# Four score banks and two job banks in PSUM, maxima one step sooner, and another order of small work in the expert stage

## The edit

The 6 PSUM banks that scores and jobs share are split 4 and 2 instead of 3 and 3. A score half then reuses the bank of the half four before it, and a job that of the job two before it. The 32 maxima of a group are laid out in a window of 13 steps that begins and ends one step sooner; the projection of a later group's queries and one transpose of values move to an earlier step too. At the start only one maximum, not two, stands ahead of the first shift. In the expert stage, batch 1's `zt`, `lt`, `ltr`, `cwt` and `pick` stand behind more expert products in the queues of TensorE, ScalarE and VectorE.

```diff
@@ -61,13 +61,13 @@
 GMAX = GT * MC
 QRING = 3
 PRING = 4
-SRING = 3
-JRING = 3
+SRING = 4
+JRING = 2
 LAG = 2
 ALONE = NS - KT
 SPLIT_AT = 3 * KT
 LIFT = 22.0
-MAX_END = 8
+MAX_END = 7
 PRE = KT - 1 - MAX_END
 EARLY = 10
 VSPLIT = [(0, 7), (7, KT)]
@@ -97,12 +97,12 @@
         if r + 1 < R:
             at(r + 1, 2, "otr", r)
         if r + 2 < R:
-            at(r, 6, "q", r + 2)
+            at(r, 5, "q", r + 2)
     for m in range(NK):
         at(1, (1, 4, 8, 11)[m], "t", m)
         at(2, (0, 1, 3, 4)[m], "kv", m)
     for u in range(2):
-        at(3, (5, 8)[u], "v", u)
+        at(3, (3, 8)[u], "v", u)
 
     at(0, 3, "ff2", 0)
     at(0, 7, "ff2", 1)
@@ -630,27 +630,29 @@
                 gelus(4, 0)
                 evacuate_late("pick", 0, 3)
                 gelus(4, 1)
-                evacuate_late("zt", 1)
                 gelus(5, 0)
                 gelus(5, 1)
-                evacuate_late("lt", 1)
+                evacuate_late("zt", 1)
                 gelus(6, 0)
                 gelus(6, 1)
+                evacuate_late("lt", 1)
                 gelus(7, 0)
                 gelus(7, 1)
                 evacuate_late("ltr", 1)
                 gelus(8, 0)
                 gelus(8, 1)
+                gelus(9, 0)
+                gelus(9, 1)
                 evacuate_late("cwt", 1)
-                gelus(9, 0)
+                gelus(10, 0)
                 evacuate_late("pick", 1, 0)
-                gelus(9, 1)
+                gelus(10, 1)
                 evacuate_late("pick", 1, 1)
-                gelus(10, 0)
+                gelus(11, 0)
                 evacuate_late("pick", 1, 2)
-                gelus(10, 1)
+                gelus(11, 1)
                 evacuate_late("pick", 1, 3)
-                for q in range(11, NQ):
+                for q in range(12, NQ):
                     gelus(q, 0)
                     gelus(q, 1)
 
@@ -1091,14 +1093,14 @@
                 dve.wait_ge(shift_mm, 2)
                 dve.wait_ge(ql_zeroed, 1)
                 dve.tensor_copy(first_shift(1), PS[0:1, 1, :]).then_inc(shift_in, 32)
-                for job, n in FIRST[:2]:
+                for job, n in FIRST[:1]:
                     evacuate(job, n)
                 dve.wait_ge(q_mm, 2)
                 low_queries(PS[:, Q_BANKS[1], :], 1, q_lo)
                 low_probabilities(0)
                 for u in range(2):
                     low_values(PS[:, V_BANKS[u], :], 0, u, v_lo)
-                for job, n in FIRST[2:]:
+                for job, n in FIRST[1:]:
                     evacuate(job, n)
                 for s in range(NS):
                     if s + 1 < NS:
@@ -1139,16 +1141,16 @@
                 for part in (2, 3, 4):
                     norm_tokens(1, part)
                 weighted(2)
-                evacuate_late("zt", 1)
                 low_hidden(4)
                 low_second(4)
                 low_hidden(5)
                 weighted(3)
                 low_second(5)
-                evacuate_late("ltr", 1)
+                evacuate_late("zt", 1)
                 low_hidden(6)
                 weighted(4)
                 low_second(6)
+                evacuate_late("ltr", 1)
                 low_hidden(7)
                 weighted(5)
                 low_second(7)
@@ -1267,9 +1269,9 @@
                     else:
 
                         pe.wait_ge(premax_read, GMAX // 2 - 1)
-                        if n == 1:
+                        if n == 0:
                             pe.wait_ge(ff_act, 2 * NB)
-                        if n == JRING - 1:
+                        else:
                             pe.wait_ge(q_lo, 2)
                     if kind == "max":
                         r, m = job[1:]
@@ -1466,11 +1468,11 @@
                     ahead(0, u)
                 for u in range(2):
                     turn_values(PS[:, V_BANKS[u], :], u).then_inc(v_mm, 1)
-                for job, n in FIRST[2:3]:
+                for job, n in FIRST[1:2]:
                     side(job, n)
                 for u in range(2):
                     ahead(1, u)
-                for job, n in FIRST[3:]:
+                for job, n in FIRST[2:]:
                     side(job, n)
                 for s in range(NS):
                     jobs = JOBS[s]
@@ -1506,14 +1508,18 @@
                 expert_out(3)
                 expert_in(5, 0)
                 expert_in(5, 1)
+                expert_out(4)
                 side_late("zt", 1)
-                expert_out(4)
                 expert_in(6, 0)
-                side_late("lt", 1)
-                side_late("ltr", 1)
                 expert_in(6, 1)
                 expert_out(5)
+                side_late("lt", 1)
                 for q in range(6, NQ):
+                    if q + 1 < NQ:
+                        expert_in(q + 1, 0)
+                        expert_in(q + 1, 1)
+                    if q == 6:
+                        side_late("ltr", 1)
                     if q == 9:
                         side_late("pick", 1, 0)
                         side_late("pick", 1, 1)
@@ -1521,12 +1527,9 @@
                     if q == 10:
                         side_late("pick", 1, 2)
                         side_late("pick", 1, 3)
-                    if q + 1 < NQ:
-                        expert_in(q + 1, 0)
-                        expert_in(q + 1, 1)
+                    expert_out(q)
                     if q == 8:
                         side_late("cwt", 1)
-                    expert_out(q)
                 side_late("outt", 1)
 
 
```

## The program it belongs to

```python
xn = layer_norm(x, ln_g, ln_b);  cn = layer_norm(context, cln_g, cln_b)
q = heads(xn @ Wq) * 64 ** -0.5
k, v = split(cn @ Wkv)                        # one key and value head for all 16 heads
attn = softmax(einsum('bhid,bjd->bhij', q, k))
out = merge(einsum('bhij,bjd->bhid', attn, v)) @ Wo
h, gate = split(xn @ Wff1)
x = x + tanh(g_xattn) * (out + (silu(gate) * h) @ Wff2)

z = layernorm(x)
probs = softmax(z @ router_w.T);  topv, topi = top_k(probs, 2)
cw = sum(one_hot(topi) * normalised(topv))
y = einsum('teh,ehd->ted', gelu(einsum('td,edh->teh', z, w1)), w2)
x = x + tanh(g_ffn) * einsum('te,ted->td', cw, y)
```

## Where the time went without the edit

| | before |
|---|---|
| median of 3 runs | 382.15 us (381.48 to 382.68) |
| time of the profiled execution | 384.74 us |
| its span on the slowest core | 383.0 us (cores 376.0 to 383.0) |
| busy, share of the span: TensorE, VectorE, ScalarE, GpSimd | 90%, 77%, 78%, 44% |
| 95 to 270 us: TensorE, VectorE, ScalarE busy (of 175 us) | 172.66, 151.22, 158.22 us |
| 305 to 325 us: TensorE busy (of 20 us) | 19.50 us |
| 325 to 345 us: TensorE busy (of 20 us) | 17.82 us |
| 345 to 365 us: TensorE busy (of 20 us) | 19.06 us |
| idle of ScalarE before the exponential of a second half (L579) | 31.4 us, 30.3 of it behind the scores (L1382) |
| idle of VectorE before the reduction of a maximum (L979) | 34.0 us, 32.3 of it behind its matmul (L1286) |

### Profiler output for the unedited kernel

One profiled execution on the slowest core, in us unless ns is written; L12 is line 12 of the kernel. 1 busy time (PEld: TensorE's weight loads), 2 busy tenths in 40 slices (PEclk: granted clock), 3 DMA queues, 4 the chain that ended last, 5 costly groups with the idle time before them and its releaser, 6 DMA issues.

```text
span 383.0 us, 9566 instructions; the slowest of 8 cores (376.0 to 383.0 us)
## 1 busy us (share of the span) xinstructions
PE 344.6 (90%) x3802; PEld 277.4 (72%) x3802; DVE 296.3 (77%) x650; ACT 298.0 (78%) x574; POOL 170.4 (44%) x199
## 2 busy tenths in 40 slices
PE   0589796988999999999999999999979999979995
PEld 0455475776887768788788778878756778969894
DVE  3769795748888879888987798899894766677675
ACT  1475755748999999899987789988868989668782
POOL 3116623466766534487676577777742000000000
PEclk9999989889999999999999999999998999999999
DMA  6433095010001003000100100010000000000000
GB/s 174 139 72 113 11 268 163 3 27 3 2 2 30 2 2 74 2 3 3 30 3 0 29 2 3 10 22 2 2 2 3 3 2 2 0 3 0 15 2 15
DMA packets 6584, 11.85 MB, mean 31 GB/s; under 512 B 1290, under 2 KB 4108, under 8 KB 6540
## 3 DMA queue, kind: packets, MB, share of 16 engines
q1 hardware_dynamic: 5196, 6.98, 7.2%
q0 software_dynamic: 1056, 4.19, 4.1%
q10 hardware_dynamic: 288, 0.07, 0.1%
HBM read 8.00 MB, written 0.26 MB: 22 GB/s over the span
## 4 chain that ended last, share of the span: by engine, by line
PE 65%; DVE 12%; ACT 7%; issue 5%; DMA 4%; SPq 3%; DVEq 2%; POOL 1%; POOLq 1%; ACTq 0%
PE PS L1381 11%; PE PS L1382 9%; PE PS L1286 9%; PE PS L1429 5%; PE PS L1447 5%; PE PS L1404 5%; PE PS L1408 4%; PE PS L1406 4%; SPq L414 3%; DVE cm L979 2%; DMA QL<-mxT 2%; PE PS L1240 2%; PE PS L1318 2%; DMA ctx_sb<-ctx_dram 2%; DVE PL L1023 2%
## 5 line engine op out<-in xcount | busy, mean ns | idle before, releaser
L979 DVE TENSOR_REDUCE cm<-PS 128x1 f32<-128x400 f32 x224 | 121.1, 569 | 34.0 <-PE PS L1286 32.3
L769 POOL TENSOR_TENSOR PL<-P,PH 128x512 f16<-128x512 f32 (+1 forms) x91 | 105.6, 1160 | 83.2 <-ACT P L585 78.6
L1381 PE MATMUL PS<-QH,K 128*128 128x512 f32 (+1 forms) x208 | 97.6, 469 | 6.4 <-DVE PL L1023 3.8
L1404 PEld LDWEIGHTS PS<-VH,PH 128*128 128x128 f16 (+1 forms) x832 | 75.8, 98 | 26.9 <-issue 15.8
L1404 PE MATMUL PS<-VH,PH 128*128 128x65 f16 (+1 forms) x832 | 89.6, 197 | 5.8 <-POOL PL L769 5.0
L1406 PE MATMUL PS<-VL,PH 128*128 128x64 f16 (+1 forms) x832 | 88.6, 194 | 0.0
L1408 PE MATMUL PS<-VH,PL 128*128 128x65 f16 (+1 forms) x832 | 88.3, 195 | 0.0
L579 ACT ACTIVATE PH<-PS 128x512 f16<-128x512 f32 (+1 forms) x104 | 62.0, 597 | 31.4 <-PE PS L1382 30.3
L1382 PE MATMUL PS<-QL,K 128*128 128x512 f32 (+1 forms) x208 | 83.4, 401 | 0.0
L1023 DVE TENSOR_TENSOR PL<-PS,PH 128x512 f16<-128x512 f32 (+1 forms) x104 | 70.8, 681 | 9.0 <-ACT PS L575 8.4
L1408 PEld LDWEIGHTS PS<-VH,PL 128*128 128x128 f16 (+1 forms) x832 | 77.5, 99 | 0.0
(11 more groups left out here) (198 smaller groups left out, 521.7 us busy)
## 6 DMA issues: line engine op xcount, KB each, us to landing
w_raw<-w_dram POOLq DMA_DIRECT2D x2, 2048.0 KB, 16.9
QH<-QH SPq DMA_DIRECT2D x8, 256.0 KB, 2.9
K<-K SPq DMA_DIRECT2D x2, 416.0 KB, 3.9
ctx_sb<-ctx_dram SPq DMA_DIRECT2D x3, 256.0 KB, 6.1
ctx_sb<-ctx_dram SPq DMA_DIRECT2D x1, 768.0 KB, 6.2
wq_sb<-Wq_dram SPq DMA_DIRECT2D x1, 512.0 KB, 7.0
w_raw<-Wff_dram SPq DMA_DIRECT2D x1, 512.0 KB, 8.8
wo_sb<-Wo_dram SPq DMA_DIRECT2D x1, 512.0 KB, 10.6
```

What stands on the lines that cost most here:

```text
L769: nc.gpsimd.tensor_tensor(PL[0:kp, s % PRING, CH:GC], P32[0:kp, s % 2, CH:GC], PH[0:kp, s % PRING, CH:GC], ALU.subtract).then_inc(lo_rest, 1)
L979: dve.tensor_reduce(cm[:, m // MC, m % MC:m % MC + 1], bank[:, 0:MCHUNKS[m % MC][1]], AX.X, ALU.max).then_inc(free, 1)
L1381: pe.matmul(bank, K1[b][:, ks], QH[:, c0:c0 + CH], start=True, stop=False)
L1404: pe.matmul(O[:, half, o0:o0 + DH + 1], hi, VH[0:kp, b, kt, :], start=(kt == 0 and k == 0), stop=False, skip_group_check=True)
```

## On the chip

Slower: a run takes 4.8% more time than it did.

The changed kernel takes 400.3 us (median of 4 runs, 400.27 to 400.54) against 381.88 us (median of 4): a ratio of 1.048, interval 1.0446 to 1.0514. That is 18.4 us slower, far above the range.

What follows compares the result with a forecast made beforehand. It took TensorE to bound the kernel where the change acts. From 382.15 us it subtracted 6.3 us of removed waits and added 4.5 us of new waits at the job banks, giving 380.4 us, range 375.5 to 387.0.

Steps and rivals of the forecast that it cites:

- maxima alone are read fast enough, since VectorE idles between them: In the ring of two job banks: a maximum behind only maxima does not wait for its bank; no cost counted.
- banks held by other jobs: In the job ring of two: maxima wait behind jobs that ScalarE evacuates late, 4.5 us added together.
- six transposes of O: In the job ring: the second maximum behind each transpose of O waits about 0.5 us, 3.0 us in all.
- The gain from the score ring: At the scores: four score banks end the 3.8 us in which scores waited for VectorE.
- The gain from the moves: Maxima one step sooner and batch-1 expert work behind more matmuls: 1.0 us and 1.5 us saved.
- the earlier shift row: Maxima placed one step sooner send the shift row sooner: up to 1.2 us saved, counted as 1.0.
- the wait of the second expert product for the low hidden half: In the expert stage: of 2.1 us of such waiting, the 1.6 us wait should go.
- the wait at the logits' transpose: In the expert stage: 0.6 us of waiting at this transpose may go, within the 1.5 us counted there.
- That TensorE bounds the kernel: Where the change acts: a wait taken from TensorE shortens the kernel by about itself, and a new one lengthens it.
- The other side that I named: Job ring: all 22 transposes and projections cost 0.5 us each, 11.0 us in all, ending at 386.9 us; slower had chance 0.34.

## Review

### Why the prediction was wrong

**The main cause.** The job ring of two banks makes TensorE wait, in program order, for banks that VectorE and ScalarE have not read yet. Going from three score and three job banks to four and two, with everything else of the change in place, took the time from 377.4 to 400.3 us (23.4 us by the ratios); with three score and two job banks, one left idle, it was 401.0 us. So the loss is the third job bank's.

**The failed step: "maxima alone are read fast enough, since VectorE idles between them".** It priced the ring of two at nothing behind maxima. Idle time of the reader says that it has time on average; what counts is whether one bank's round trip fits between two uses of it. The trace before had both numbers. The second maximum of a step was loaded 0.87 us behind the third of the step before, which was loaded at 252.87; that one's reduction is the last of three in this row of VectorE:

```profile
252.39 1.67 DVE L979 TENSOR_REDUCE cm<-PS 128x1 f32<-128x400 f32 x3
```

The row ends at 254.06, so from load to read that bank took 1.19 us, more than the 0.87 us. With two banks the measured round trip was 1.24 us, and maxima waited 16.9 us in 45 places. Cutting the reductions to 64 columns took these waits to 0.7 us and the cost of the rings from 23.4 to 14.7 us. So this term, put at nothing, was worth 8.7 us, some 3 us either way. In the Trainium skill, "Perfetto Trace Analysis", the section on optimization strategy says that one gap that repeats on the engine that should be full can point to too few buffers in PSUM. The trace agrees: 0.41 us, step after step.

**Mis-sized: banks held by other jobs.** For maxima that wait behind another kind of job I counted 4.5 us: 3.0 for six transposes of O and 1.5 for all else. The transposes were right, 3.5 us in six waits. The rest was not: maxima waited 6.7 us behind six query projections, 3.1 us behind two value transposes, 2.7 us behind four key transposes, 2.9 us behind three others. I took it that a projection adds little, since it already held back all but one maximum with three banks. But the second maximum comes after the weighing and falls on the projection's bank, which ScalarE must copy and VectorE subtract. ScalarE, VectorE and the weight load of that maximum, after:

```profile
261.00 1.21 ACT L480 ACTIVATE QH<-PS 64x512 fp32r<-64x512 f32 x2
...
262.14 1.38 DVE L805 TENSOR_TENSOR QL<-PS,QH 64x512 fp32r<-64x512 f32 x2
...
263.57 0.19 PEld L1288 LDWEIGHTS PS<-K,QH 128*128 128x128 f32 x1 [1.10 <-DVE QL L805]
```

TensorE loaded the projection's last weights by 260.56, and its bank came free at 263.52, after two engines in turn. With reductions of 64 columns, which leave hardly any wait on a reduction, the change of rings still cost 14.7 us, beside 17.7 us of waits of this kind. That is the measure of this term, against the 4.5 us counted.

**The gain from the score ring did not come.** I took 3.8 us for it, all of the scores' waits for VectorE by the matmul rows. By weight loads these waits were 5.3 us before, 3.4 us after, and 3.7 us with three score banks and two job banks: what shortened them was mostly that TensorE now lost its time at the job banks. What is left after is three waits:

```profile
300.17 0.19 PEld L1383 LDWEIGHTS PS<-QH,K 128*128 128x128 f32 x1 [1.09 <-DVE PL L1025]
...
303.48 0.19 PEld L1383 LDWEIGHTS PS<-QH,K 128*128 128x128 f32 x1 [1.73 <-DVE PL L1025]
...
305.67 0.13 PEld L1383 LDWEIGHTS PS<-QH,K 128*65 128x65 f32 x1 [0.61 <-DVE PL L1025]
```

They fall where VectorE, with no idle time shown from 294 to 306 us, does the norm of batch 0's tokens (L912 to L934) between reductions and the subtractions that the scores wait for. Before, 3.8 of the 5.3 us lay beside the same work, from 276 to 286 us. So the waits that I had counted were mostly VectorE's lateness there, and the fourth bank did not make up for it. The time without the fourth score bank was 401.0 us, against 400.3 us with it, within the intervals. Only in round 7, which has no maxima, is a gain to be seen: 29.4 us in all kernels with four score banks, 29.8 to 29.9 with three.

**The gain from the moves was right in kind and larger.** I counted 2.5 us, 1.0 for the earlier shift row and 1.5 in the expert stage. With everything of the change but the ring sizes (the moves alone) the kernel took 377.4 us, 5.0 us less than before. Rounds 1 to 6, the stretch with most of the maxima, were 3.2 us shorter, where the scores' waits for the shift rows had been 3.6 us by weight loads (1.2 by the matmul rows from which I counted). The stretch after round 7 was 1.9 us shorter with the moves alone, and 1.4 us in the changed kernel. That is about what I counted, but in part by luck, as it did not come where I had it: the wait of the second expert product for the low hidden half stayed at 2.0 us of 2.1, and the wait at the logits' transpose (0.6 us) went.

**That TensorE bounds the kernel held in the main.** Against the moves alone, the waits of maxima at their weight loads rose from 3.7 to 35.8 us, and the kernel took 19.8 us more in rounds 1 to 6 and 3.1 us more up to the end of the first round (median of the cores). So a wait at the load cost about 0.7 of itself, as in the steps of three maxima, where 0.41 us of wait made the step about 0.3 us longer. Some of it may have replaced idle time that TensorE had anyway (the weighing's loads idled 15.9 us for no visible reason with the moves alone and 8.9 us after); how much was not separated. VectorE has a part in the time too: the short reductions alone took 7.6 us off the kernel before.

The other side that I named, 22 jobs that hold a bank at 0.5 us each, 11.0 us in all and 386.9 us in the end, was the larger part of the story, still counted low (18.9 us of waits in 21 places, and 14.7 us of cost with short reductions). It left out the maxima's own waits and kept the gain from the score ring.

The terms add up to the miss. I forecast 1.8 us faster and measured 18.4 us slower, 20.2 us apart: 8.7 for the maxima's own waits, 10.2 (14.7 - 4.5) for the other jobs, 3.8 for the score ring, less 2.5 that the moves brought beyond my count.

### What to carry to other kernels

Before taking a bank from a ring, read one buffer's round trip from the timeline, from the producer's issue to the reader's end, and set it against the distance between the producer's uses of that buffer in the smaller ring. Do so for each kind of job in the ring, those with two readers first: here a projection's bank, which two engines read in turn, made the next maximum wait 1.1 us, and TensorE, which takes its jobs in order, had to stop for it. A change of several parts should be timed in parts: here the moves were worth 5.0 us by themselves, and the rings hid them.

### What was not expected of the hardware

TensorE's waits show at the weight loads and hardly at the matmuls: the same waits on the reductions are 16.9 us in 45 places by the loads' rows, and 0.7 us in one place by the matmuls'. The matmul group of the maxima instead grew from 359 to 381 ns in the mean. A pair of maxima, before and after, shows where the wait went:

```profile
253.74 0.53 PE L1286 MATMUL PS<-K,QH 128*128 128x402 f32 x2
...
269.00 0.82 PE L1288 MATMUL PS<-K,QH 128*128 128x402 f32 x2
```

Before, the rows of the two matmuls overlap: one alone is 0.34 to 0.35 us long, and the pair 0.53. After, the second waits for its bank and is loaded at 269.38, just behind the end of the first one's row, so almost no gap shows and the pair counts 0.82 us as busy. My sum had started from the matmul rows. In the Trainium skill, "Perfetto Trace Analysis", the section on the per-instruction lifecycle says that the end of a matmul is estimated in the profile and not observed; no run here shows a matmul's true end.

A reduction of 400 columns from PSUM took 570 ns and one of 64 columns 221 ns: by an estimate from these two sizes about 1.04 ns a column (349 ns by 336 columns) and some 155 ns fixed. So the short reduction took only 0.35 us out of a round trip of 1.24 us; half of that trip, 0.61 us, lies between the weight load and the start of the reduction.
